# A graph-attention kernel on one core: one-hot tiles move from VectorE to ScalarE and GpSimd, and the scores are turned ahead of the sums

## The chip, the cores and the metric

The kernel runs on one core of a Trainium2 chip, as one program. The metric is the device time of one execution in microseconds (us), the median of several executions. Lower is better. A difference of about 1% is what a measurement of this kernel can tell from none.

## The reference

A network of two layers over 3125 nodes of 256 features and 50000 edges sorted by destination. Each layer has a graph attention, then a feed-forward part (in layer 0 eight routed experts, in layer 1 a capped MLP). The change touches only the attention, which for each layer and head is:

```
s   = einsum('ehd,ehd->eh', Q[dst], K[src] (+ 0.2*rel[type] in layer 0)) / sqrt(d)
ex  = exp(s - segment_max(s, dst)[dst])
out = segment_sum(ex[:, :, None] * V[src], dst) / segment_sum(ex, dst)
```

Layer 0 has 4 heads of 64, layer 1 has 8 heads of 32.

## The kernel before

Edges are sorted into groups of 256 that share a block of 128 destination nodes. A slot is 128 edges, one per partition. There are 440 slots (NS), a quad is 4 slots, a chunk is 16 slots or four quads (CHUNKS is 28, the last chunk is half filled). `stage_attention` runs once per layer and all engines work through the chunks in a software pipeline; the order on each queue is written out by hand, and semaphores tie the queues together.

GpSimd gathers each slot's key and value rows from DRAM into `ring`, a ring of 36 slots (L963). From slot 36 on a gather waits until TensorE has summed the pair of slots whose place it takes (`agg_done`, counted in pairs of slots). So the first quad of chunk k+2 takes the place of the last quad of chunk k-1, and the second quad of chunk k+2 that of the first quad of chunk k. Nothing else is queued on GpSimd in this stage.

VectorE makes the transposed one-hots `ohT` of half a chunk (L1004, in layer 0 one for the node and one for the relation type). TensorE uses them in `q_of_edges` to fetch each edge's query (`pQ`, L1280) and relation (`pR`, L1269, layer 0). Then, quad by quad, VectorE adds the relation to the key (L1018, layer 0), multiplies by the query (L1031) and sums over each head (L1040). Four quads on, TensorE turns the chunk's scores so that edges lie along the row (`turn_scores`, L1292), VectorE scans for segment maxima (`scans`, L1049 and L1052), TensorE turns them back (`turn_maxima`), and VectorE joins them across slots (`join`, L1072 to L1094), ending with the difference score minus maximum (L1094).

ScalarE waits for that difference, takes exponents (L1209), and scales the value rows (`weight`, L1240): all four quads of a chunk in layer 0, quads 1 and 3 in layer 1, where VectorE does quads 0 and 2 (L1124). Each quad also needs a one-hot tile `oh[j]` of 128 x 512 float32 that says which node of the block an edge goes to. Tiles 1 and 3 are made by ScalarE, in four Abs passes (L1226) and one Relu pass (L1229). Tiles 0 and 2 are made by VectorE in one comparison (L1114). TensorE multiplies `oh[j]` with the weighted values (`sums`, L1318), two slots to a pair, and VectorE adds each pair to the node block's sums (`accumulate`, L1138).

In iteration p VectorE works on the scores of chunk p, on the maxima of chunk e = p-1, and adds the sums of chunks e-1 and e. TensorE's queue in iteration p is q_of_edges(p,0); sums(e-1,1); sums(e-1,2); turn_scores(e); q_of_edges(p,1); turn_maxima(e); sums(e-1,3); q_of_edges(p,2); q_of_edges(p,3); sums(e,0). VectorE's scans(e) follow head_sums(p,0), and turn_scores(e) needs all head_sums of chunk e, the last of which ends iteration p-1.

Of the kernel before, what the change touches and what calls it, by code (L numbers as in the profile page):

```python
# [18 lines left out]
ALU = mybir.AluOpType  # L19
# [3 lines left out]
P = 128  # L23
# [11 lines left out]
NS = 2 * NG  # L35
QUAD = 4
SPC = 16
# [3 lines left out]
RING = 36  # L41
# [816 lines left out]
def stage_attention(nc, c, sem, dram, layer):  # L858
# [9 lines left out]
    CQ = SPC // QUAD  # L868
    RQ = RING // QUAD
    TABLES = 2 if layer == 0 else 1  # L870
    SCALAR_WEIGHTS = (0, 1, 2, 3) if layer == 0 else (1, 3)
    SCALAR_ONEHOTS = (1, 3)
    with ExitStack() as ctx:
        def sb(name, shape, dt):
            return ctx.enter_context(nc.sbuf_tensor(T + name, shape, dt))
# [59 lines left out]
        def quad_live(k, j):  # L935
            return 0 <= k < CHUNKS and CQ * k + j < QUADS
# [19 lines left out]
        with nc.Block() as block:  # L956

            @block.gpsimd
            def _(pool):
                for sl in range(NS):  # L960
                    if sl >= RING and sl % 2 == 0:
                        pool.wait_ge(agg_done, (sl - RING) // 2 + 1)
                    nc.gpsimd.indirect_dma_start(  # L963
                        out=ring[:, sl % RING, 0:2 * D], out_offset=None, in_=dram.kv,
                        in_offset=bass.IndirectOffsetOnAxis(ap=c.other[:, sl:sl + 1], axis=0)
                    ).then_inc(gathered[sl // QUAD % RQ], 16)
# [28 lines left out]
            def _(dve):  # L995
                def make_ohT(hh):
                    if hh >= 2 * CHUNKS:
                        return
                    u = hh % 2
                    dve.wait_ge(rows_in[u], (hh // 2 + 1) * 16 * TABLES)  # L1000
                    if hh >= 2:
                        dve.wait_ge(q_ready, min((hh - 1) * HALF // 2, PAIRS))
                    for k in range(TABLES):
                        ins = nc.vector.tensor_scalar(ohT[u][:, k, :], rows[u][:, k, :], c.lane[:, 0:1], None,  # L1004
                                                      ALU.is_equal)
                    ins.then_inc(ohT_made, 1)

                def keys_of(gq):
                    return ring[:, place(gq), 0:D]
# [95 lines left out]
                        nc.vector.tensor_tensor(a, a, alpha[:, :].unsqueeze(2).broadcast_to([P, H, n]),  # L1105
                                                ALU.mult).then_inc(rescaled, 1)

                def onehot(k, j):
                    if not quad_live(k, j) or j in SCALAR_ONEHOTS:
                        return  # L1110
                    gq = CQ * k + j
                    if k:
                        dve.wait_ge(agg_done, 2 * (gq - CQ) + 2)
                    nc.vector.tensor_tensor(oh[j][:, :, :], c.iota[:, :].unsqueeze(1).broadcast_to([P, QUAD, P]),  # L1114
                                            c.low[:, QUAD * gq:QUAD * gq + QUAD].unsqueeze(2).broadcast_to([P, QUAD, P]),
                                            ALU.is_equal).then_inc(oh_made[j], 1)

                def weight(k, j):
                    if not quad_live(k, j) or j in SCALAR_WEIGHTS:
                        return  # L1120
# [31 lines left out]
                for p in range(CHUNKS + 2):  # L1152
                    e = p - 1
                    if p < CHUNKS:
                        make_ohT(2 * p + 1)
                    relations(p, 0)
                    accumulate(e - 1, 1, 0)
                    product(p, 0)
                    accumulate(e - 1, 1, 1)
                    head_sums(p, 0)  # L1160
                    scans(e)
                    relations(p, 1)
                    accumulate(e - 1, 2, 0)
                    product(p, 1)
                    accumulate(e - 1, 2, 1)
                    head_sums(p, 1)
                    join(e)
                    if p < CHUNKS:
                        make_ohT(2 * p + 2)
                    relations(p, 2)  # L1170
                    onehot(e, 0)
                    accumulate(e - 1, 3, 0)
                    weight(e, 0)
                    product(p, 2)
                    accumulate(e - 1, 3, 1)
                    head_sums(p, 2)
                    rescale(e)
                    onehot(e, 2)
                    relations(p, 3)
                    accumulate(e, 0, 0)  # L1180
                    product(p, 3)
                    accumulate(e, 0, 1)
                    head_sums(p, 3)
                    weight(e, 2)
# [3 lines left out]
            def _(act):  # L1188
                def spread_flags(k):
                    if not 0 <= k < CHUNKS:  # L1190
                        return
                    if k >= 2:
                        act.wait_ge(diff_done, k - 1)
                    for u in range(2):
                        last = nc.scalar.activation(flags[k % 2][:, u, :, :],
                                                    c.scan[:, u, k, :].unsqueeze(1).broadcast_to([P, H, G]), ACT.Copy)
                    last.then_inc(flagged, 1)

                def exponents(k):
                    if not 0 <= k < CHUNKS:  # L1200
                        return
                    n, r = live_slots(k), k * SPC % RING
                    act.wait_ge(diff_done, k + 1)
                    if k * SPC + n > RING:
                        act.wait_ge(agg_done, (k * SPC + n - RING) // 2)
                    runs = [(0, n)] if r + n <= RING else [(0, RING - r), (RING - r, n)]
                    for lo, hi in runs:
                        to = (r + lo) % RING
                        last = nc.scalar.activation(ring[:, to:to + hi - lo, 2 * D:2 * D + H],  # L1209
                                                    diff[:, :, lo:hi].rearrange("p h s -> p s h"), ACT.Exp)  # L1210
                    last.then_inc(exp_done, 1)
                    if k:
                        act.wait_ge(dropped, k)
                        if k >= 2:
                            act.wait_ge(rescaled, 2 * (k - 1))
                        nc.scalar.activation(alpha[:, :], drop[:, :], ACT.Exp,
                                             scale=c.cross[:, k:k + 1]).then_inc(alpha_done, 1)
# [26 lines left out]
                aways = Steps(act, oh_away)  # L1244
                spread_flags(0)
                for k in range(CHUNKS):
                    exponents(k)
                    spread_flags(k + 1)
                    for j in range(CQ):
                        onehot(k, j)  # L1250
                        weight(k, j)

            @block.tensor
            def _(pe):
# [69 lines left out]
                for p in range(CHUNKS + 2):  # L1324
                    e = p - 1
                    q_of_edges(p, 0)
                    sums(e - 1, 1)
                    sums(e - 1, 2)
                    turn_scores(e)
                    q_of_edges(p, 1)  # L1330
                    turn_maxima(e)
                    sums(e - 1, 3)
                    q_of_edges(p, 2)
                    q_of_edges(p, 3)
                    sums(e, 0)
# [957 lines left out]
```

## Time and profile before

| | us |
|---|---|
| median of 3 runs | 2650.21 (2643.07 to 2661.84) |
| the profiled execution's own time | 2656.94 |
| its span in the trace | 2655.2 |
| gathers of layer 0, first start to last start | 259.9 to 920.8 |
| gathers of layer 1, first start to last start | 1651.2 to 2277.3 |

The busy time of an engine is an average over stages with very different limits, so the two attention stages are read by themselves. A stretch from 330 to 930 us lies in layer 0's attention, one from 1740 to 2260 us in layer 1's.

### The profile page before, as it was taken

How to read it: one execution, taken by the hardware profiler on the slowest of the kernel's cores; microseconds unless marked ns; L12 is line 12 of the kernel's file. 1: busy time of each engine (PE TensorE's matmuls, PEld its weight loads, DVE VectorE, ACT ScalarE, POOL GpSimd, SP SyncE). 2: the span in 40 equal slices, each digit the busy share in tenths (PEclk: the TensorE clock that was granted, in tenths of full speed). 3: DMA queues.
4: the chain of work that ended last, by engine and by line, in shares of the span. 5: the costliest groups of instructions: out<-in, count | busy, mean ns of one | idle time of the engine just before them, and what ended most of it. 6: DMA issues, size and time to landing. Idle time of an engine off the chain costs nothing. (4 is left out here: it accounts for less than half of the span.)

```text
span 2655.2 us, 38924 instructions
## 1 busy us (share of the span) xinstructions
PE 1815.6 (68%) x8961; PEld 1217.6 (46%) x8961; DVE 1941.0 (73%) x3898; ACT 1354.2 (51%) x4961; POOL 1004.3 (38%) x1064
## 2 busy tenths in 40 slices
PE   4991677777777644327999137677777777667998
PEld 1440455555555432214666014455555555444655
DVE  5658899999999848517453778798888988660591
ACT  1230388888887854412222112477778877724222
POOL 1330766666666500030000410767666666202000
PEclk9895799999999978558999569898889888877899
DMA  2110877777777801113221113777777777410001
GB/s 75 43 52 27 250 217 214 224 224 221 214 218 220 182 26 36 64 67 122 99 99 58 52 49 109 235 213 204 208 204 204 208 205 200 77 38 0 25 10 39
DMA packets 153532, 347.17 MB, mean 131 GB/s; under 512 B 32005, under 2 KB 64326, under 8 KB 152710
## 3 DMA queue, kind: packets, MB, share of 16 engines
q0 software_dynamic: 72800, 237.30, 31.1%
q1 hardware_dynamic: 80549, 107.76, 13.3%
q8 instruction: 75, 1.23, 0.2%
q14 instruction: 108, 0.88, 0.1%
HBM read 315.79 MB, written 29.17 MB: 130 GB/s over the span
## 5 line engine op out<-in xcount | busy, mean ns | idle before, releaser
L963 POOL DMA_INDIRECT L_att_ring<-kv_table,other_node x880 | 863.8, 982 | 597.4 <-issue 236.4
L1240 ACT ACTIVATE L_att_ring<-L_att_ring 128x64 f32<-128x64 f32 (+1 forms) x3520 | 805.8, 319 | 0.0
L1318 PE MATMUL L_att_pA<-L_att_ring,L_att_oh 128*128 128x260 f32 (+1 forms) x1760 | 521.6, 445 | 269.9 <-ACT L_att_ring L1240 94.0
L1318 PEld LDWEIGHTS L_att_pA<-L_att_ring,L_att_oh 128*128 128x128 f32 x1760 | 363.6, 219 | 392.9 <-issue 333.4
L1280 PE MATMUL L_att_pQ<-q_place,L_att_ohT 128*128 x2640 | 381.1, 291 | 46.9 <-issue 27.3
L1280 PEld LDWEIGHTS L_att_pQ<-q_place,L_att_ohT 128*128 128x128 bf16 x2640 | 253.2, 103 | 150.5 <-issue 95.1
L1031 DVE TENSOR_TENSOR L_att_ring<-L_att_pQ,L_att_ring 128x1024 f32<-128x1024 f32 x220 | 266.7, 1212 | 14.2 <-DMA L_att_ring<-kv_table,other_node 10.0
L1040 DVE TENSOR_REDUCE L_att_s<-L_att_ring 128x16 f32<-128x1024 f32 (+1 forms) x220 | 265.7, 1208 | 0.5
L1138 DVE TENSOR_TENSOR sums<-L_att_pA,sums 128x260 f32 (+1 forms) x440 | 185.0, 420 | 74.2 <-PE L_att_pA L1318 60.7
L1209 ACT ACTIVATE L_att_ring<-L_att_diff 128x64 f32<-128x64 f32 (+5 forms) x74 | 22.1, 321 | 320.3 <-DVE L_att_diff L1094 320.3
L1894 POOL DMA_INDIRECT combine_y<-expert_out,place x25 | 40.3, 1611 | 306.5 <-PEq L1886 296.1
L1018 DVE TENSOR_TENSOR L_att_ring<-L_att_ring,L_att_pR 128x1024 f32<-128x1024 f32 x110 | 132.7, 1206 | 16.3 <-DMA L_att_ring<-kv_table,other_node 16.3
L1226 ACT ACTIVATE L_att_oh<-iota,low_of_node 128x128 f32<-128x128 f32 x440 | 138.9, 386 | 0.0
L1269 PE MATMUL L_att_pR<-rel_parts,L_att_ohT 64*128 64x64 bf16 x1320 | 60.4, 196 | 103.2 <-DVE L_att_ring L1018 85.5
L1807 PE MATMUL experts_pH<-experts_xT,experts_w 128*128 128x512 f32 x256 | 115.7, 608 | 4.8 <-ACT experts_xT L1832 4.8
L1817 PE MATMUL experts_pY<-experts_w,experts_hT 128*128 128x256 f32 x512 | 112.4, 380 | 3.4 <-ACT experts_hT L1837 3.4
L1269 PEld LDWEIGHTS L_att_pR<-rel_parts,L_att_ohT 64*128 64x128 bf16 x1320 | 47.5, 98 | 140.1 <-DVE L_att_ring L1018 72.2
L1817 PEld LDWEIGHTS experts_pY<-experts_w,experts_hT 128*128 128x128 f32 x512 | 96.7, 190 | 19.3 <-ACT experts_hT L1837 6.6
L1832 ACT ACTIVATE experts_xT<-experts_pX 128x512 f32<-128x512 f32 x16 | 9.6, 597 | 173.4 <-PE experts_pX L1795 173.4
L2138 PE MATMUL last_pH<-last_hT,last_w 128*128 (+2 forms) x224 | 93.0, 568 | 2.9 <-ACT last_gT L2099 2.4
L2147 PE MATMUL last_pY<-last_w,last_gT 128*128 128x256 f32 x400 | 93.0, 386 | 0.0
L1837 ACT ACTIVATE experts_hT<-experts_pH,b1T 128x512 f32<-128x512 f32 x64 | 44.0, 687 | 82.7 <-PE experts_pH L1807 82.7
(385 smaller groups left out, 2758.3 us busy)
## 6 DMA issues: line engine op xcount, KB each, us to landing
L_att_rows<-low_of_edge SPq DMA_DIRECT2D x112, 256.0 KB
experts_w<-in_L_ffn_w SPq DMA_DIRECT2D x16, 1024.0 KB
L_att_rows<-type_of_edge SPq DMA_DIRECT2D x56, 256.0 KB
L_att_ring<-kv_table,other_node POOLq DMA_INDIRECT x880
kv_table<-L_qkv SPq DMA_DIRECT2D x52, 256.0 KB, 2.0
L_att_starts<-segment_starts SPq DMA_DIRECT2D x336, 4.0 KB
expert_in<-gate_zeros SPq DMA_DIRECT2D x4, 1024.0 KB
experts_x<-expert_in SPq DMA_DIRECT2D x8, 512.0 KB
```

Of the source, the lines that this page charges most:

```text
L963: nc.gpsimd.indirect_dma_start(out=ring[:, sl % RING, 0:2 * D], out_offset=None, in_=dram.kv, in_offset=bass.IndirectOffsetOnAxis(ap=c.oth ...
L1018: nc.vector.tensor_tensor(keys, keys, pR[:, :, :].unsqueeze(2).broadcast_to([P, QUAD, H, HD]), ALU.add).then_inc(added, 1)
L1031: nc.vector.tensor_tensor(keys, pQ[gq % 2][:, :, :], keys, ALU.mult).then_inc(prod_done, 1)
L1040: nc.vector.tensor_reduce(s[k % 2][:, :, QUAD * j:QUAD * j + QUAD].rearrange("p h s -> p s h"), by_heads(keys_of(gq)), AX.X, ALU.add).then ...
L1138: nc.vector.tensor_tensor(row, pA[gp % 2][:, :], row, ALU.add).then_inc(acc_done, 1)
L1226: aways(nc.scalar.activation(oh[j][:, i, :], c.iota[:, :], ACT.Abs, scale=-1.0, bias=c.low[:, QUAD * gq + i:QUAD * gq + i + 1]))
L1240: last = nc.scalar.activation(v, v, ACT.Copy, scale=ring[:, i, 2 * D + h:2 * D + h + 1])
L1269: last = nc.tensor.matmul(pR[:, i, :], ohT[hh % 2][0:NREL, 1, lanes], c.rel[:, part, :], start=part == 0, stop=part == 2)
L1280: last = nc.tensor.matmul(pQ[gq % 2][:, 2 * a + i, :], ohT[hh % 2][:, 0, lanes], c.q[:, bass.ds(b, 1), part, :].rearrange("p o d -> p (o d)"),
L1318: last = nc.tensor.matmul(pA[gp % 2][:, :], oh[j][:, i, :], ring[:, gq % RQ * QUAD + i, D:2 * D + H], start=i % 2 == 0, stop=i % 2 == 1)
L1807: last = nc.tensor.matmul(pH[f % 2][:, :], w1[u][:, k, f * P:(f + 1) * P], xT[:, k, :], start=k == 0, stop=k == C2 - 1)
L1817: last = nc.tensor.matmul(pY[a // 2][:, a % 2, :], hT[:, f, a * P:(a + 1) * P], w2[u][:, f, :], start=f == 0, stop=f == FC - 1)
```

## The change

It has four parts.

1. The one-hot tile of quad 0 is made by ScalarE in both layers, as those of quads 1 and 3 are. The tiles of quads 0 and 1 of a chunk, and the flags of the next chunk, are queued ahead of the chunk's exponents, which wait for the difference.
2. The tile of quad 2 is made by GpSimd, in four comparisons of 128 x 128 with one column each, queued between its gathers: ahead of the first gather of the quad eight quads on from the chunk's first (slot 32 + 16k for chunk k). VectorE makes no such tile any more.
3. VectorE makes its transposed one-hots of half a chunk in one instruction instead of one per table (layer 0; in layer 1 there is one table anyway).
4. On TensorE turn_scores(e) is queued ahead of sums(e-1,1) and sums(e-1,2), not behind them.

```diff
-    SCALAR_ONEHOTS = (1, 3)
+    SCALAR_ONEHOTS = (0, 1, 3)
+    POOL_ONEHOTS = (2,)
...
             def _(pool):
-                for sl in range(NS):
+                def onehot(k, j):
+                    if not quad_live(k, j):
+                        return
+                    gq = CQ * k + j
+                    if k:
+                        pool.wait_ge(agg_done, 2 * (gq - CQ) + 2)
+                    for i in range(QUAD):
+                        at = QUAD * gq + i
+                        last = nc.gpsimd.tensor_scalar(oh[j][:, i, :], c.iota[:, :], c.low[:, at:at + 1], None,
+                                                       ALU.is_equal)
+                    last.then_inc(oh_made[j], 1)
+
+                for sl in range(NS + SPC):
+                    for j in POOL_ONEHOTS:
+                        k, at = divmod(sl + SPC - QUAD * (j + 1) - RING, SPC)
+                        if at == 0:
+                            onehot(k, j)
+                    if sl >= NS:
+                        continue
                     if sl >= RING and sl % 2 == 0:
                         pool.wait_ge(agg_done, (sl - RING) // 2 + 1)
...
-                    for k in range(TABLES):
-                        ins = nc.vector.tensor_scalar(ohT[u][:, k, :], rows[u][:, k, :], c.lane[:, 0:1], None,
-                                                      ALU.is_equal)
-                    ins.then_inc(ohT_made, 1)
+                    nc.vector.tensor_scalar(ohT[u][:, :, :], rows[u][:, :, :], c.lane[:, 0:1], None,
+                                            ALU.is_equal).then_inc(ohT_made, 1)
...
-                    onehot(e, 0)
                     accumulate(e - 1, 3, 0)
...
                     rescale(e)
-                    onehot(e, 2)
                     relations(p, 3)
...
                 for k in range(CHUNKS):
+                    onehot(k, 0)
+                    onehot(k, 1)
+                    spread_flags(k + 1)
                     exponents(k)
-                    spread_flags(k + 1)
                     for j in range(CQ):
-                        onehot(k, j)
+                        if j > 1:
+                            onehot(k, j)
                         weight(k, j)
...
                     q_of_edges(p, 0)
+                    turn_scores(e)
                     sums(e - 1, 1)
                     sums(e - 1, 2)
-                    turn_scores(e)
                     q_of_edges(p, 1)
```

## Rows read from the trace of the kernel before

**Rows 1.** The page: busy time and share of the span.

```profile
PE 1815.6 (68%) x8961; PEld 1217.6 (46%) x8961; DVE 1941.0 (73%) x3898; ACT 1354.2 (51%) x4961; POOL 1004.3 (38%) x1064
```

**Rows 2.** Line 1094 alone in the stretches 330:930 and 1740:2260 (first, last start).

```profile
L1094 DVE TENSOR_TENSOR L_att_diff<-L_att_s,L_att_end_maxima x24: 224/224/226, 352.2 to 908.0; 128x64 f32<-128x64 f32 x24
...
L1094 DVE TENSOR_TENSOR L_att_diff<-L_att_s,L_att_end_maxima x22: 291/291/293, 1758.0 to 2244.6; 128x128 f32<-128x128 f32 x22
```

**Rows 3.** Busy time of the engines (PE, PEld, DVE, ACT, POOL) in the two stretches.

```profile
330.00:930.00 600.00, 435.05 (x3291) 317.82 (x3291) 557.65 (x1005) 491.00 (x1952) 374.00 (x389) 0.95 0.76 215
...
1740.00:2260.00 520.00, 380.21 (x1917) 275.01 (x1916) 465.35 (x827) 410.71 (x1768) 358.02 (x359) 0.90 0.72 205
```

**Rows 4.** The gathers, line 963, by layer: durations and idle time before them.

```profile
L963 POOL DMA_INDIRECT L_att_ring<-kv_table,other_node x440: 940/946/1683, 259.9 to 920.8; - x147
...
  PE L_att_pA L1318: 119.6, 53
...
L963 POOL DMA_INDIRECT L_att_ring<-kv_table,other_node x440: 940/946/1779, 1651.2 to 2277.3; - x147
...
  PE L_att_pA L1318: 69.2, 49
```

**Rows 5.** Timeline of VectorE, layer 0 (start, us, line, idle before).

```profile
617.46 0.88 DVE L1004 TENSOR_SCALAR L_att_ohT<-L_att_rows,place_of_lane 128x1024 bf16<-128x1024 bf16 x2
...
618.25 1.22 DVE L1018 TENSOR_TENSOR L_att_ring<-L_att_ring,L_att_pR 128x1024 f32<-128x1024 f32 x1
619.38 0.69 DVE L1114 TENSOR_TENSOR L_att_oh<-iota,low_of_node 128x512 f32<-128x512 f32 x1
619.99 0.42 DVE L1138 TENSOR_TENSOR sums<-L_att_pA,sums 128x260 f32 x1
...
634.06 0.41 DVE L1049 TENSOR_TENSOR_SCAN L_att_running_max<-L_att_starts,L_att_pM 64x128 f32<-64x128 bf16 x1 [1.14 <-PE L_att_pM L1292]
```

**Rows 6.** Timeline of TensorE, layer 0: sums and turned scores.

```profile
631.85 1.99 PE L1318 MATMUL L_att_pA<-L_att_ring,L_att_oh 128*128 128x260 f32 x8 [1.83 <-DVE sums L1138]
633.68 0.27 PE L1292 MATMUL L_att_pM<-ident,L_att_s 128*64 128x128 f32 x1
```

**Rows 7.** Timeline of ScalarE, layer 0.

```profile
622.19 1.26 ACT L1226 ACTIVATE L_att_oh<-iota,low_of_node 128x128 f32<-128x128 f32 x4
...
624.02 7.73 ACT L1240 ACTIVATE L_att_ring<-L_att_ring 128x64 f32<-128x64 f32 x32
...
641.61 0.31 ACT L1209 ACTIVATE L_att_ring<-L_att_diff 128x64 f32<-128x64 f32 x1 [4.21 <-DVE L_att_diff L1094]
```

**Rows 8.** Waits of VectorE in layer 1, stretch 1740:2260 (us in total, times, longest).

```profile
DVE sums L1138 <- PE L_att_pA L1318: 25.0, 33, 1.6
DVE L_att_running_max L1049 <- PE L_att_pS L1292: 13.6, 22, 1.5
```

**Rows 9.** Timeline of GpSimd, layer 0: gathers at work, and one that waits.

```profile
617.72 1.04 POOL L963 DMA_INDIRECT L_att_ring<-kv_table,other_node  x1 [0.30 <-issue]
619.07 0.95 POOL L963 DMA_INDIRECT L_att_ring<-kv_table,other_node  x1 [0.31 <-issue]
623.77 1.05 POOL L963 DMA_INDIRECT L_att_ring<-kv_table,other_node  x1 [3.76 <-PE L_att_pA L1318]
```

**Rows 10.** Timeline of GpSimd in other stages: its compute instructions.

```profile
4.05 0.29 POOL L137 CAST iota<-q_place 128x128 f32<-128x128 int32 x1
...
29.72 0.40 POOL L591 TENSOR_SCALAR L_rel_in<-L_rel_in 64x64 f32<-64x64 f32 x1 [25.25 <-DMA L_rel_in<-in_L_gnn_rel_w]
30.18 0.23 POOL L592 CAST rel_parts<-L_rel_in 64x64 bf16<-64x64 f32 x1
30.49 0.30 POOL L593 TENSOR_TENSOR L_rel_rest<-L_rel_in,rel_parts 64x64 f32<-64x64 f32 x1
...
51.27 0.67 POOL L600 TENSOR_TENSOR L_rest<-L_qkv,q_place 128x256 f32<-128x256 f32 x1 [19.81 <-ACT L_qkv L647]
52.01 0.40 POOL L601 CAST q_place<-L_rest 128x256 bf16<-128x256 f32 x1
```

**Rows 11.** Timeline of layer 1: a gather of GpSimd beside VectorE's weights.

```profile
1922.82 1.77 POOL L963 DMA_INDIRECT L_att_ring<-kv_table,other_node  x1 [0.30 <-issue]
...
1922.56 1.22 DVE L1124 TENSOR_TENSOR L_att_ring<-L_att_ring 128x1024 f32<-128x1024 f32 x1
```

More of the change, by code:

```diff
@@ L1106, in rescale @@
                                                 ALU.mult).then_inc(rescaled, 1)
[L1108 to L1116, printed above, removed]
                 def weight(k, j):
```

## The prediction

> **What bounds the kernel now.** The page comes first: VectorE is the busiest engine at 73% of the span, GpSimd shows 38% [rows 1]. That is an average over ten stages, so I go to the stage that changes. The difference of line 1094 falls once per chunk and clocks the pipeline. In layer 0 it falls 24 times from 352.2 to 908.0, 23 intervals of 24.17 us; in layer 1 22 times from 1758.0 to 2244.6, 21 intervals of 23.17 us [rows 2]. Busy time by stretch gives what each engine needs of that. In layer 0 VectorE is busy 557.65 of 600 us, ScalarE 491.00; in layer 1 465.35 and 410.71 of 520 [rows 3]. So in layer 0 VectorE sets the pace (22.5 us of 24.17) and ScalarE needs 491.00/600 x 24.17 = 19.8 us.
>
> GpSimd looks half idle, and it is not. A gather is 0.95 us with 0.30 us of issue ahead of it, and starts 1.25 us after the last one (also [rows 9]: 617.72, 619.07, the first of them stretched to 1.04). Sixteen of these are 20.0 us per chunk. The 440 gathers of layer 0 run from 259.9 to 921.8 (920.8 plus one gather), 661.9 us, of which the waits for TensorE are 119.6 less the 0.30 us of issue in each of 53, so 103.7; the work is 558.2 us, 1.269 per slot or 20.3 per chunk. In layer 1 the run is 627.1 us, the true waits 69.2 - 49 x 0.30 = 54.5, the work 572.6 us, or 20.8 per chunk [rows 4]. GpSimd's slack is thus 103.7 us in the one layer and 54.5 in the other: 3.8 and 2.0 us per chunk. This is the number on which the change turns.
>
> **VectorE's side.** Removed are two one-hot tiles per chunk. The tile starts at 619.38 and the next instruction at 619.99, so 0.61 each (its 0.69 overlaps the next), 1.2 us per chunk [rows 5]. Turned scores ahead of the sums: the scan waits 1.14 us for them, since the transpose starts at 633.68 right behind sums that began at 631.85 after a wait of 1.83 for VectorE's own additions [rows 5, 6]. Behind q_of_edges alone it is ready in time, so 1.1 us goes in layer 0; in layer 1 the same wait is 13.6 us in 22 chunks, 0.6 each [rows 8]. What is queued behind the moved transpose is sums(e-1,1): it now waits for the last head_sums of chunk e, some 0.3 to 0.5 us, while the addition that reads it stands more than 1.9 us behind that head_sums (two ohT, 0.79, and line 1018, 1.13 [rows 5]). I cost it at nothing; without that cover it would be 0.4 us per chunk. Two ohT instructions as one: the pair takes 618.25 - 617.46 = 0.79 us [rows 5], one start-up less saves some 0.08, twice per chunk, 0.15 us in layer 0. Its bounds are 0 and 0.2 if the rate per element stays. VectorE's demand becomes 24.17 - 1.2 - 1.1 - 0.15 = 21.7 us in layer 0. In layer 1 also the waits for sums (25.0 us, 1.1 per chunk [rows 8]) mostly go, since ScalarE starts the weights of quad 1 directly after the exponents, about 1.8 us earlier: 23.17 - 1.2 - 0.6 - 0.9 = 20.5.
>
> **ScalarE's side.** One tile is 624.02 - 622.19 = 1.83 us. It is idle 4.21 us before the exponents, and the tiles of quads 0 and 1 are now made in that idle time [rows 7]. Demand in layer 0: 19.8 + 1.8 = 21.6 us, as much as VectorE's 21.7; in layer 1, 18.3 + 1.8 = 20.1. Moving the flags ahead costs nothing, for join reads them a chunk later. The new waits of the tiles for agg_done are for sums of the previous chunk, released before ScalarE gets there.
>
> **GpSimd's side.** Added are four comparisons per chunk, X us together, in 27 chunks, 26 of them ahead of the last gather. Every later gather is queued behind them, and VectorE's keys behind those. Their own wait (agg_done of quad 2 one chunk back, count 8k-2) is below that of the gather they stand before (8k-1), so it adds nothing. The trace has no such comparison on GpSimd; the nearest rows bound it. The only TENSOR_SCALAR, 64 columns, took 0.40 us, 0.46 start to start with a semaphore between (29.72 to 30.18) [rows 10]. Without the semaphore and with the slope of the casts (0.23 for 64 columns, 0.29 for 128) 128 columns would be about 0.40 start to start, X = 1.6. The other end takes all beyond a common fixed part as slope: a cast and a two-input sum of 64 columns are 0.23 and 0.30, the sum of 256 is 0.67, so some 0.16 is fixed; (0.40 - 0.16)/64 per column gives 0.63 for 128, 0.57 start to start, X = 2.3. A ceiling is the two-input instruction of 256 columns, 0.74 start to start, X = 3.0. None can be below nothing. I take 0.5 each, between the first two, and 0.1 for changing over: X = 2.1.
>
> **The sum.** With GpSimd never idle after the start (some 3 us remain, slot 36 waits for the first sums), layer 0's gathers take 558.2 + 3 + 26X, against 661.9: -100.7 + 26X. With X = 2.1 that is -46. Its period is 20.3 + 2.1 = 22.4, above the 21.7 of the other two, so GpSimd is the bound there and they fit. Layer 1's take 572.6 + 3 + 26X + 8 against 627.1: -43.5 + 26X = +11. The 8 us are for more collisions: a gather beside VectorE's weights took 1.77 us instead of 0.95 [rows 11], now GpSimd has no idle time in which such a meeting is free, and 0.3 us per chunk is a third of one. The drain behind the last gather is 4 us shorter per layer, as VectorE has removed work there too. Together (-100.7 - 43.5 - 8) + 52X = -152.2 + 109.2 = -43. I allow 3 us for friction between three engines within 0.8 us of each other in layer 0: -40. The profiled execution took 2656.9 us, span 2655.2 and 1.7 around it, so 2617 on its scale; it lies 6.7 above the median of the runs shown, and on theirs it is 2650.2 - 40 = 2610.
>
> **A rule against this change.** In the trace a gather that starts inside VectorE's two-input multiplication of 1.22 us is held to 1.77 [rows 11]. The Trainium skill, SBUF - State Buffer, section Who interferes with whom, says that a VectorE instruction with two SBUF inputs and a GpSimd instruction that reads SBUF exclude each other for a whole instruction; the comparisons read SBUF, so they would be held by the weights, the join and the rescaling, and hold them. The row agrees in kind.
>
> **The rivals.** (a) The comparisons are cheap, X = 1.6 or less. Then layer 0 is bound by ScalarE and VectorE at 21.7 to 21.9: (24.17 - 21.8) x 26 + 4 = -66, and layer 1 gets -43.5 + 42 - 4 = -6; 2650 - 72 = 2578. For it: the casts' slope. (b) The slower side: a comparison costs 0.95 us start to start, because the per-edge column is fetched anew in each of the four and the instruction has no fast path, X = 3.8. Then -152 + 198 = +46, 2696. All of it comes from GpSimd's queue: layer 0 is level (-3), layer 1, with its smaller slack, pays +50. It decides from X = 2.9, where the sum is zero; the kernel is slower by over 1% from X = 3.4. For it: the one TENSOR_SCALAR row is already the slowest of its size. Against: 256 columns of two inputs took 0.74. (c) The gain is eaten by exclusion. If a held comparison or gather costs one 0.82 us stretch (1.77 - 0.95) per chunk [rows 11], that is 53 x 0.8 = 42 us, less the 8 already counted: 2610 + 34 = 2644, no change. For it: join and rescaling have two SBUF inputs as well. Against: a comparison is short, and VectorE's long instructions of layer 0 read one operand from PSUM. (d) The merged ohT falls off its fast rate. At the rate of line 1018, 1.13 us for 1024 columns, 2048 would take 2.3 us instead of 0.79, 3.0 more per chunk in layer 0, so the whole gain is lost, about 2650.
>
> **How the numbers follow.** The forecast (X from 1.8 to 2.5, 2595 to 2631) 0.50; (a) 0.13; (b) 0.15; (c) 0.17; (d) 0.05. The range takes (a), the forecast and (c) with X up to 3.1: 2578 to 2662, which leaves out most of (b) and a little of (a) and (d). About 1% is what a measurement of this kernel can tell from none: faster than 2624 means X below 2.4, which is (a) and 0.42 of the forecast, 0.55; within 1% the rest of the forecast, (c), (d) and the lower part of (b), 0.28; slower 0.17.
>
> **What would show it.** The comparisons' start-to-start time on GpSimd, 0.5 us; GpSimd's waits for TensorE near nothing in both layers; the gathers' run about 616 us in layer 0 and 638 in layer 1; periods of line 1094 of 22.4 and about 23.2; line 1018 waiting for gathers, not line 1049 for turned scores; ScalarE's idle time before the exponents about 1 us in layer 0. The forecast is wrong if GpSimd still waits for TensorE in layer 0 (then X was small, or the pipeline's loop over the ring is the bound), or if gathers of 1.7 us become common.

## The result

| | median us | runs | ratio to the kernel before |
|---|---|---|---|
| before | 2647.65 | 20 | |
| changed | 2659.9 | 20 | 1.0048, 95% interval 1.0031 to 1.0065 |

The kernel became 12 us slower, 0.5%. That is less than the 1% named above, though the interval, from 20 runs of each, leaves out equality. The forecast was 40 us faster, 2610. The time lies just inside the range (upper end 2662), on the other side of no change. The profiled execution of the changed kernel took 2677.9 us (span 2676.2), 18 above its median, and 9 us of that lie ahead of layer 0's attention, where nothing was changed (the first gather starts at 268.9, not 259.9). So the two profiles are compared by stretches and by the time per chunk, not by their spans.

The page of the changed kernel, busy time of each engine and its share:

```profile
PE 1857.8 (69%) x8961; PEld 1219.3 (46%) x8961; DVE 1887.6 (71%) x3732; ACT 1455.0 (54%) x5241; POOL 1155.4 (43%) x1280
```

The line of the difference, now 1111, in layer 0 and then in layer 1 (ns min/median/max, first and last start):

```profile
L1111 DVE TENSOR_TENSOR L_att_diff<-L_att_s,L_att_end_maxima x25: 224/286/294, 335.9 to 915.7; 128x64 f32<-128x64 f32 x25
...
L1111 DVE TENSOR_TENSOR L_att_diff<-L_att_s,L_att_end_maxima x22: 291/291/453, 1763.9 to 2267.1; 128x128 f32<-128x128 f32 x22
```

Its engines in layer 0's stretch (busy us and instructions of PE, PEld, DVE, ACT, POOL; granted clock, DMA share, GB/s):

```profile
330.00:930.00 600.00, 470.79 (x3313) 333.06 (x3313) 536.73 (x917) 532.90 (x2065) 441.90 (x495) 0.89 0.73 216
```

The gathers, now line 982, in layer 0 and then in layer 1, each with what they waited for (us, times):

```profile
L982 POOL DMA_INDIRECT L_att_ring<-kv_table,other_node x440: 940/946/1377, 268.9 to 926.3; - x147
...
  PE L_att_pA L1326: 53.9, 51
...
L982 POOL DMA_INDIRECT L_att_ring<-kv_table,other_node x440: 942/947/2069, 1653.3 to 2305.0; - x147
...
  PE L_att_pA L1326: 11.2, 38
```

Against [rows 1] VectorE lost 53 us of work and GpSimd gained 151. Against [rows 2] the period of layer 0 is (915.7 - 335.9)/24 = 24.16 us, the same to 0.01; that of layer 1 is (2267.1 - 1763.9)/21 = 23.96, up 0.8. So in layer 0 all the work taken from VectorE bought nothing, and in layer 1 GpSimd's new work is paid for wherever it exceeds the 2.0 us per chunk that GpSimd had waited before.

The gathers tell the two cases apart, against [rows 4]. In layer 1 GpSimd no longer waits for TensorE (11.2 us, all of it the 0.30 us of issue in 38 of them): it is the bound, as forecast. In layer 0 it still waits 53.9 - 51 x 0.30 = 38.6 us. That was named ahead as the sign that the forecast is wrong, with the pipeline's loop over the ring as one of two causes.

### The profile page after: what moved, and what is told of

Read it like the earlier page. It is cut to its first block and busy times, and to the rows that moved or that the text cites. A ratio compares the mean times of both kernels' runs of the same rounds, so it can differ in the third digit from the quotient of the medians.

```text
span 2676.2 us, 39254 instructions
## 1 busy us (share of the span) xinstructions
PE 1857.8 (69%) x8961; PEld 1219.3 (46%) x8961; DVE 1887.6 (71%) x3732; ACT 1455.0 (54%) x5241; POOL 1155.4 (43%) x1280
## 5 line engine op out<-in xcount | busy, mean ns | idle before, releaser
L1326 PE MATMUL L_att_pA<-L_att_ring,L_att_oh 128*128 128x260 f32 (+1 forms) x1760 | 537.0, 449 | 241.3 <-DVE sums L1145 127.6
L1326 PEld LDWEIGHTS L_att_pA<-L_att_ring,L_att_oh 128*128 128x128 f32 x1760 | 355.1, 218 | 369.8 <-issue 317.7
L1288 PE MATMUL L_att_pQ<-q_place,L_att_ohT 128*128 x2640 | 399.3, 300 | 45.4 <-issue 24.2
L1288 PEld LDWEIGHTS L_att_pQ<-q_place,L_att_ohT 128*128 128x128 bf16 x2640 | 261.0, 106 | 161.6 <-issue 97.2
L1231 ACT ACTIVATE L_att_oh<-iota,low_of_node 128x128 f32<-128x128 f32 x664 | 209.6, 387 | 0.0
L969 POOL TENSOR_SCALAR L_att_oh<-iota,low_of_node 128x128 f32<-128x128 f32 x216 | 151.3, 713 | 14.7 <-PE L_att_pA L1326 12.9
L1234 ACT ACTIVATE L_att_oh<-L_att_oh 128x512 f32<-128x512 f32 x166 | 104.6, 630 | 5.2
```

Of the source, the lines that this page charges most:

```text
L969: last = nc.gpsimd.tensor_scalar(oh[j][:, i, :], c.iota[:, :], c.low[:, at:at + 1], None, ALU.is_equal)
L1231: aways(nc.scalar.activation(oh[j][:, i, :], c.iota[:, :], ACT.Abs, scale=-1.0, bias=c.low[:, QUAD * gq + i:QUAD * gq + i + 1]))
L1288: last = nc.tensor.matmul(pQ[gq % 2][:, 2 * a + i, :], ohT[hh % 2][:, 0, lanes], c.q[:, bass.ds(b, 1), part, :].rearrange("p o d -> p (o d)"),
L1326: last = nc.tensor.matmul(pA[gp % 2][:, :], oh[j][:, i, :], ring[:, gq % RQ * QUAD + i, D:2 * D + H], start=i % 2 == 0, stop=i % 2 == 1)
```

## Where layer 0 goes: a round trip over the ring

One chunk of the changed kernel, followed through all engines (the timeline of the changed kernel; columns are start, duration, engine, line, operation and, in brackets, idle time before and what ended it).

```profile
608.57 0.94 POOL L982 DMA_INDIRECT L_att_ring<-kv_table,other_node  x1 [2.10 <-PE L_att_pA L1326]
...
612.55 0.94 POOL L982 DMA_INDIRECT L_att_ring<-kv_table,other_node  x1 [0.30 <-issue]
...
618.68 1.22 DVE L1035 TENSOR_TENSOR L_att_ring<-L_att_ring,L_att_pR 128x1024 f32<-128x1024 f32 x1 [1.73 <-DMA L_att_ring<-kv_table,other_node]
...
626.01 0.29 DVE L1111 TENSOR_TENSOR L_att_diff<-L_att_s,L_att_end_maxima 128x64 f32<-128x64 f32 x1
...
626.34 0.40 ACT L1214 ACTIVATE L_att_ring<-L_att_diff 128x32 f32<-128x32 f32 x2 [2.82 <-DVE L_att_diff L1111]
...
630.90 1.99 PE L1326 MATMUL L_att_pA<-L_att_ring,L_att_oh 128*128 128x260 f32 x8
...
632.29 0.94 POOL L982 DMA_INDIRECT L_att_ring<-kv_table,other_node  x1 [1.45 <-PE L_att_pA L1326]
```

Read it as a circle. Sums of quad 0 of chunk k free the ring places of quad 1 of chunk k+2 (608.57). The fourth of its gathers starts at 612.55, and its rows are there at 618.68, where VectorE waited 1.73 us for them. Line 1035 of quad 1 stands in VectorE's queue ahead of the join of chunk k+1, so the difference falls at 626.01. ScalarE, which had waited 2.82 us, takes exponents and weights, TensorE sums at 630.90, and at 632.29 the next quad 1 can be gathered. The circle takes 632.29 - 608.57 = 23.7 us and comes round once per chunk: 4.0 for the gathers, 6.1 from the start of the last one to its rows in use, 7.3 on VectorE, 0.3, 4.6 on ScalarE, 1.4 on TensorE. No engine on it is full, every one waits for the one ahead. The leg of ScalarE has a second branch beside it: TensorE fetches the queries of quad 3 ahead of these sums. In the chunk shown both end within 0.1 us of each other (ScalarE's scaling of quad 0 at 630.80, the fetch at 630.87); in 13 of 20 chunks in the middle of the layer the sums start 0.4 to 0.9 us behind ScalarE, right behind that fetch.

The same places in the timeline of the kernel before:

```profile
599.57 1.16 POOL L963 DMA_INDIRECT L_att_ring<-kv_table,other_node  x1 [3.58 <-PE L_att_pA L1318]
...
603.53 0.96 POOL L963 DMA_INDIRECT L_att_ring<-kv_table,other_node  x1 [0.31 <-issue]
...
610.64 1.19 DVE L1018 TENSOR_TENSOR L_att_ring<-L_att_ring,L_att_pR 128x1024 f32<-128x1024 f32 x1
```

Here line 1018 comes 7.1 us behind the start of the fourth gather and does not wait (it does so for quad 1 in 4 of 21 chunks). Over 85 quads of each kernel's layer 0 (the first 16 and the last 9 left out) the keys of quad 1 were taken 6.87 us (median) behind that start in the kernel before. In the changed one VectorE had to wait for quad 1 in 20 of 21 chunks, and all its waits in this stretch but one are for quad 1; when it waited, the rows came 6.4 us (median, 4.9 to 7.3) behind it. So the kernel before was about half a microsecond per chunk away from being held by this trip.

## The experiments

Time per chunk is from line 1111 (1094 in kernels without the new code above it), from its 4th start in a layer to its 26th, divided by 22. Ratios are to the kernel before, run on the same chip beside each kernel.

| kernel | layer 0 | layer 1 | median us | ratio, 95% interval |
|---|---|---|---|---|
| before | 24.13 | 23.24 | | |
| changed | 24.15 | 24.12 | 2659.9 | 1.0048 (1.0031 to 1.0065) |
| e1: tile 2 on VectorE | 23.43 | 21.60 | 2587.8 | 0.9762 (0.9746 to 0.9778) |
| e2: join early | 23.10 | 23.63 | 2625.3 | 0.9912 (0.9896 to 0.9929) |
| e3: 40 slots in layer 0 | 22.94 | 24.19 | 2640.2 | 0.9970 (0.9952 to 0.9987) |
| e4: half rows | 23.49 | 24.03 | 2646.5, one run | |
| e5: e1 and e2 | 23.94 | 23.59 | 2636.4 | 0.9945 (0.9928 to 0.9961) |
| e6: e1 and e3 | 22.19 | 21.48 | 2561.2 | 0.9670 (0.9654 to 0.9686) |
| e7: GpSimd's tile alone | 25.04 | 24.45 | 2701.3 | 1.0177 (1.0144 to 1.0209) |
| e8: turned scores first alone | 23.92 | 22.98 | 2634.8 | 0.9950 (0.9935 to 0.9965) |
| e9: before with 40 slots | 23.99 | 23.23 | 2645.9 | 0.9994 (0.9973 to 1.0014) |
| e10: ScalarE's tile alone | 23.54 | 21.57 | 2587.8 | 0.9773 (0.9756 to 0.9789) |
| e11: comparisons a quad later | 23.46 | 23.59 | 2642.8 | 0.9987 (0.9971 to 1.0002) |

**e1. Tile 2 back on VectorE.**

```diff
-    POOL_ONEHOTS = (2,)
+    POOL_ONEHOTS = ()
...
                     rescale(e)
+                    onehot(e, 2)
                     relations(p, 3)
```

> The changed kernel with the tile of quad 2 back on VectorE, nothing added on GpSimd. Theory A (layer 0 is held by the round trip over the ring: sums of quad 0, four gathers, their landing, line 1018, join, exponents, weights of quad 0, sums of quad 0 one chunk on): GpSimd's comparisons are not in that trip, so layer 0 keeps 24.0 to 24.2 us per chunk; layer 1, held by GpSimd's queue, falls from 23.96 to 21.5 to 22.3; together some 45 us less, about 2615. Theory B (the comparisons hold both layers): layer 0 falls to VectorE's 22.3 as well, about 2570. Theory C (exclusion between VectorE and GpSimd stretches the join): layer 0 falls by 0.5 to 1 us per chunk.

Layer 1 fell by 2.5 us per chunk to 21.60, in the range of theory A. Layer 0 fell by 0.7 to 23.43, which neither A (24.0 to 24.2) nor B (22.3) had, and theory C (0.5 to 1 us) did: the comparisons lengthen the trip by way of the join, as e7 and e11 show. The whole gain, 72 us, is more than A's 45. So the tile on GpSimd cost 72 us of a kernel that would otherwise have gained 60. What remains in layer 0 at 23.43, C alone does not say; e6 does.

**e2. The join ahead of quad 1's work.**

```diff
                     accumulate(e - 1, 1, 0)
+                    scans(e)
                     product(p, 0)
                     accumulate(e - 1, 1, 1)
                     head_sums(p, 0)
-                    scans(e)
+                    join(e)
                     relations(p, 1)
...
                     sums(e - 1, 1)
+                    turn_maxima(e)
                     sums(e - 1, 2)
                     q_of_edges(p, 1)
-                    turn_maxima(e)
```

> The changed kernel with the scans one step earlier and the join ahead of quad 1's work, turn_maxima behind sums(e-1,1): the difference no longer stands behind the keys of quad 1, so the trip over the ring takes two chunks. Theory A: layer 0 falls from 24.16 to GpSimd's work of about 22.5 us per chunk, 40 to 45 us less, about 2618; layer 1 stays at 24 (GpSimd). Theories B and C: layer 0 unchanged within 0.3, the time within 10 us of the changed kernel, or above it by waits for the turned maxima.

Layer 0 fell by 1.05 us per chunk with all of GpSimd's work still there, and GpSimd stopped waiting for TensorE; B and C had it unchanged within 0.3. It ended at 23.1, not 22.5, because GpSimd's own work turned out to be 23 (the run of its gathers in layer 0 is 632 us, its waits 4 of them). The 35 us less fall short of A's 40 to 45. The comparisons no longer meet the join here, which took 2.46 us again; so the exclusion, at most 0.5 us of the 1.05, does not account for the fall alone. Layer 1 fell by 0.5, where A had it stay.

**e3. A ring of 40 slots in layer 0.** The tiles lie in the place of x, which layer 0 has unchanged from the input.

```diff
+    RING = 40 if layer == 0 else 36
...
+        if layer == 0:
+            oh = [c.x[:, 2 * j:2 * j + 2, :].rearrange("p t (a b) -> p (t a) b", b=P) for j in range(CQ)]
...
+                if layer == 0:
+                    sp.wait_ge(agg_done, PAIRS)
+                    sp.dma_start(c.x[:, 0:8, :], x_in[0:8 * P, :].rearrange("(t p) d -> p t d", p=P)).then_inc(x_back, 16)
```

> The changed kernel with a ring of 40 slots in layer 0 (36 in layer 1): each gather waits for sums one quad earlier. The one-hot tiles lie in the space of x, which is loaded again from the input behind the last sums (about 5 us). Theory A: layer 0 falls to about 22.5 us per chunk, VectorE's waits for gathers and GpSimd's waits for TensorE both go, about 2620 with the reload. Theories B and C: layer 0 stays at 24.16 and the kernel is up to 5 us slower.

No instruction of the loop is changed, only how far GpSimd may run ahead, and layer 0 fell by 1.2 us per chunk, to less than the 23.43 of e1, which has no comparisons at all. GpSimd's waits, stretch 350 to 850 (us in total, times, longest), of the changed kernel:

```profile
POOL L_att_ring L982 <- issue: 85.7, 291, 0.3
POOL L_att_ring L982 <- PE L_att_pA L1326: 42.1, 42, 2.9
```

And of this one:

```profile
POOL L_att_ring L986 <- issue: 97.5, 328, 0.3
POOL L_att_ring L986 <- PE L_att_pA L1334: 6.5, 23, 0.3
```

6.5 us in 23 is nothing but the 0.30 us of issue: now GpSimd is the bound in layer 0 too, at 22.9 us per chunk. VectorE still waits for gathers (21.9 us in 500), where A had those waits go, and the time is 20 us above A's 2620; 0.4 us per chunk more than A's 22.5 is somewhat over half of that, and the rest was not followed up.

**e4. Half rows.** The gathers fetch 256 values instead of 512 from the table seen as rows of half the length. Left out are the values of the edges (a constant 1 stands in their place) and the right rows.

```diff
-                        out=ring[:, sl % RING, 0:2 * D], out_offset=None, in_=dram.kv,
+                        out=ring[:, sl % RING, 0:D], out_offset=None,
+                        in_=dram.kv.rearrange("r (u d) -> (r u) d", u=2),
```

> The changed kernel with gathers of half a row (the keys' half of a row of the halved table; the values are a constant 1), so the transfer is half as long while GpSimd's instructions are as long as before. Left out: the gathered values, and the right rows. Theory A: landing is shorter by 1 to 2 us and layer 0 falls from 24.16 by as much, to 22.5 to 23.2, layer 1 stays near 23.9 since GpSimd's queue holds it. Theory B: both stay.

When VectorE waited, the rows came 5.1 us (median of 21) behind the start of the fourth gather instead of 6.4, and the period fell by 0.66: the landing is a leg of the trip, though not all of the 1.3 us came back, and 23.49 lies above the 22.5 to 23.2 expected. The table behind e11 shows where it went: TensorE comes to the sums of quad 0 later. VectorE still waited for quad 1 in 21 of 21 chunks. Layer 1 stayed.

**e7. GpSimd's tile alone,** in the kernel before.

```diff
+    POOL_ONEHOTS = (2,)
...
                     rescale(e)
-                    onehot(e, 2)
                     relations(p, 3)
```

with GpSimd's loop as in the change.

> The kernel before with the tile of quad 2 on GpSimd and nothing else changed. Trip and queue theory: layer 0 stays at 24.1 within 0.3 us per chunk although VectorE has 0.6 less to do, since the trip is as long; layer 1 goes from 23.24 to GpSimd's work of 23.9 to 24.3; together 15 to 30 us slower. If VectorE's work held layer 0, it falls to 23.5 and the kernel is level.

Worse than either expectation, by 51 us where 15 to 30 were expected: 25.04 in layer 0, where VectorE had 0.6 less to do. Three of VectorE's lines, stretch 350 to 850, in the kernel before (busy us, mean ns of one, idle us ahead): the product, and two instructions of the join.

```profile
L1031 DVE TENSOR_TENSOR L_att_ring<-L_att_pQ,L_att_ring 128x1024 f32<-128x1024 f32 x83 | 100.2, 1208 | 0.0
...
L1077 DVE TENSOR_TENSOR L_att_neighbours<-L_att_ends_in_order,slot_links 128x128 f32<-128x128 f32 x21 | 6.1, 292 | 0.7
...
L1079 DVE TENSOR_TENSOR L_att_end_maxima<-L_att_neighbours,L_att_ends_in_order 128x64 f32<-128x64 f32 x21 | 4.7, 226 | 0.7
```

The same three in e7:

```profile
L1050 DVE TENSOR_TENSOR L_att_ring<-L_att_pQ,L_att_ring 128x1024 f32<-128x1024 f32 x81 | 98.2, 1212 | 0.0
...
L1096 DVE TENSOR_TENSOR L_att_neighbours<-L_att_ends_in_order,slot_links 128x128 f32<-128x128 f32 x20 | 8.7, 436 | 0.7
...
L1098 DVE TENSOR_TENSOR L_att_end_maxima<-L_att_neighbours,L_att_ends_in_order 128x64 f32<-128x64 f32 x20 | 8.6, 429 | 0.7
```

The product, with one operand in PSUM, is as fast as before. Two instructions of the join, both operands in SBUF, are 0.14 and 0.20 us slower each: the comparisons are at work just then. In the changed kernel a join between 622.75 (line 1089) and 626.01 took 3.26 us, and one at 645.65 to 648.19, which no comparison met, 2.54. Over 20 chunks the join takes 2.94 us on the mean in the changed kernel and 2.93 in e7, against 2.47 before and 2.48 in e1. This 0.46 lies on the trip, and it is most of the 0.7 that e1 got back. The rest of e7's 0.9 is not taken apart here: VectorE's waits per chunk grew by 0.3 for gathers, 0.3 for turned scores and 0.2 for sums.

**e8. Turned scores first, alone.**

```diff
+                    turn_scores(e)
                     sums(e - 1, 1)
                     sums(e - 1, 2)
-                    turn_scores(e)
```

> The kernel before with turn_scores(e) ahead of sums(e-1,1) and nothing else changed. My forecast gave it 1.1 us per chunk in layer 0 and 0.6 in layer 1, together 45 us. Trip theory: layer 0's trip holds the 1.1 us wait's place only in part (scans are inside it only through VectorE's order), so 0 to 0.5 us per chunk in layer 0 and 0.5 in layer 1: 10 to 25 us faster.

13 us, in the range of the trip theory: the scan's wait is gone in both layers, but it gave 0.2 us per chunk of the 1.1 in layer 0 and 0.26 of the 0.6 in layer 1. VectorE gets to quad 1 earlier and waits there for its keys (12.9 us in 11 waits, stretch 350 to 850).

**e10. ScalarE's tile alone:** tile 0 on ScalarE and ScalarE's new order, nothing else.

```diff
-    SCALAR_ONEHOTS = (1, 3)
+    SCALAR_ONEHOTS = (0, 1, 3)
...
+                    onehot(k, 0)
+                    onehot(k, 1)
+                    spread_flags(k + 1)
                     exponents(k)
-                    spread_flags(k + 1)
```

> The kernel before with only the tile of quad 0 on ScalarE and ScalarE's new order. VectorE has 0.6 us less to do per chunk. Trip theory: the trip also gets shorter by nothing in layer 0 (weights of quad 0 started at once before, too), so layer 0 falls by 0.3 to 0.6 only, to 23.5 to 23.8; in layer 1 quad 1's weights start 1.8 us earlier and TensorE's sums with them, 23.24 to about 22.2; together 35 us, about 2615.

60 us, where 35 were expected; the difference is mostly layer 1 (21.57, not 22.2), and why layer 1 fell further was not tested. e10 is level with e1, which has the turned scores and the single ohT besides. So this one part is worth all that the three parts without GpSimd are worth together. The expectation also had the trip unchanged. It became 0.3 us shorter: the flags stood between the exponents and the weights of quad 0, and from the exponents' start to the end of those weights it is 4.37 us on the mean instead of 4.65.

**e6 and e9. 40 slots with e1's and with the kernel before.**

> Tile of quad 2 on VectorE and 40 slots in layer 0's ring. Trip theory: layer 0 at 22.3 to 22.6 us per chunk like the join early, layer 1 unchanged at 21.6, about 2567 with 5 us for loading x again. If something else than the ring held layer 0 at 23.43, it stays there.

> The kernel before with 40 slots in layer 0's ring and nothing else changed (tiles in the space of x, loaded again). Control for the trip theory: before the change VectorE's own work and its wait for turned scores hold layer 0, the keys of quad 1 are about 0.5 us early, so a longer ring gives at most 0.1 to 0.2 us per chunk: 24.0, the time level within 5 us. If the ring held the kernel before as it holds the changed one, layer 0 falls to 23.5 or below, 15 us or more.

This pair, with e1, settles that the ring holds layer 0 once VectorE has less to do. The longer ring gives the kernel before 0.14 us per chunk, for VectorE's work holds that one. It gives e1 1.24, since e1's VectorE was held by the ring. In e6 VectorE waits for no gather at all in layer 0. From the waits of all engines, stretch 350 to 850 (us in total, times, longest), these two are the only ones of ScalarE and VectorE:

```profile
ACT L_att_ring L1234 <- DVE L_att_diff L1120: 13.3, 22, 1.0
...
DVE sums L1164 <- PE L_att_pA L1346: 1.3, 3, 0.4
```

22.19 us is VectorE's own time (busy 491.5 of 500 us); the forecast's 21.7 plus the 0.6 of the tile it keeps is 22.3. e6, at 2561.2 us, is the fastest kernel here: 3.3% under the one before.

**e5. Tile on VectorE and the join early.**

> Tile of quad 2 on VectorE and the join early, both edits of the two runs before together. If the trip over the ring and GpSimd's queue are the two bounds and nothing else is, layer 0 falls from 23.43 (tile on VectorE alone) and 23.10 (join early alone) to VectorE's own work, 22.3 to 22.6 us per chunk; layer 1 stays at 21.3 to 21.7; about 2562. If the join early costs VectorE a wait for the turned maxima, layer 1 rises to 22 or more and the time stays above 2580.

A miss. The two edits do not add, the kernel is 48 us slower than e1. VectorE waits for TensorE's relations and queries (23.1 and 11.1 us in 500 us of layer 0) that it never waited for in e1, since TensorE now stands at turn_maxima and at sums ahead of q_of_edges. Most of the loss is in layer 1, 23.59 against 21.60, where VectorE waits 40.6 us in 500 for queries and the granted clock of TensorE is 0.80 on the mean against 0.92 in e1; which of the two is cause and which effect is not separated. In e2 the same order gained. Why it costs less there was not followed up, and the gain of e2 is therefore weaker evidence for the trip than e3, e6 and e9.

**e11. The comparisons a quad later,** where GpSimd waits for sums of quad 0.

```diff
-                        if at == 0:
+                        if at == QUAD:
                             onehot(k, j)
```

> The changed kernel with GpSimd's four comparisons one quad later, ahead of the gather that waits for sums of quad 0, where GpSimd was idle 1.5 to 2 us in layer 0, and away from VectorE's join. Trip and exclusion theory: the join is no longer stretched by 0.7 us, the gathers ahead of the comparisons land earlier; but the comparisons (2.3 us) outlast the idle time and then stand in the trip itself, so layer 0 moves by less than 0.5 either way; layer 1, held by GpSimd's queue, falls by what the exclusion cost, 0.4 to 0.8 us per chunk, 10 to 20 us in all. If exclusion costs nothing, layer 1 stays at 24.1.

17 us faster than the change as made. Layer 0 fell by 0.7, more than the 0.5 expected, and layer 1 by 0.5, as expected: the place of the same four instructions is worth 0.6%. Layer 0 is at 23.46, e1's time, with all of GpSimd's new work in it. The two instructions of the join, stretch 350 to 850, in the changed kernel:

```profile
L1096 DVE TENSOR_TENSOR L_att_end_maxima<-L_att_neighbours,L_att_ends_in_order 128x64 f32<-128x64 f32 x21 | 8.4, 399 | 0.7
L1094 DVE TENSOR_TENSOR L_att_neighbours<-L_att_ends_in_order,slot_links 128x128 f32<-128x128 f32 x21 | 8.3, 397 | 0.7
```

And in e11:

```profile
L1094 DVE TENSOR_TENSOR L_att_neighbours<-L_att_ends_in_order,slot_links 128x128 f32<-128x128 f32 x21 | 6.2, 293 | 0.7
...
L1096 DVE TENSOR_TENSOR L_att_end_maxima<-L_att_neighbours,L_att_ends_in_order 128x64 f32<-128x64 f32 x21 | 4.7, 225 | 0.7
```

So what the comparisons cost in layer 0 goes when they no longer meet the join. The legs of the trip, in us, means over 20 chunks in the middle of layer 0:

| leg | before | changed | e1 | e11 | e4 |
|---|---|---|---|---|---|
| first gather of quad 1 to the fourth | 3.81 | 3.88 | 3.84 | 3.90 | 3.97 |
| fourth gather to the addition of the relation | 6.88 | 6.26 | 6.24 | 6.38 | 5.14 |
| from there to the join | 4.05 | 4.07 | 4.07 | 4.07 | 4.07 |
| join, up to the difference | 2.47 | 2.94 | 2.48 | 2.48 | 2.83 |
| difference to the end of quad 0's weights | 4.91 | 4.68 | 4.63 | 4.63 | 4.70 |
| from there to the next gather, by way of the sums | 1.97 | 2.22 | 2.12 | 1.95 | 2.72 |
| sum | 24.09 | 24.05 | 23.37 | 23.42 | 23.42 |

The kernel before has slack in the second leg, where its keys lie ready.

## Layer 1: GpSimd's queue, and exclusion

The undisturbed price shows in layer 0's timeline: the last gather ahead of the comparisons and the first behind them start at 622.55 and 626.04, 3.49 us apart instead of 1.25, so X = 2.24. In layer 1 it is more. From the timeline of the changed kernel, GpSimd's instructions and VectorE's weights of quads 0 and 2 (line 1131):

```profile
1931.63 1.00 POOL L982 DMA_INDIRECT L_att_ring<-kv_table,other_node  x1 [0.30 <-issue]
...
1932.42 1.22 DVE L1131 TENSOR_TENSOR L_att_ring<-L_att_ring 128x1024 f32<-128x1024 f32 x1
1932.66 3.21 POOL L969 TENSOR_SCALAR L_att_oh<-iota,low_of_node 128x128 f32<-128x128 f32 x4
...
1936.03 1.02 POOL L982 DMA_INDIRECT L_att_ring<-kv_table,other_node  x1 [0.17 <-issue]
...
1939.83 1.21 DVE L1131 TENSOR_TENSOR L_att_ring<-L_att_ring 128x1024 f32<-128x1024 f32 x1
1939.88 1.99 POOL L982 DMA_INDIRECT L_att_ring<-kv_table,other_node  x1 [0.30 <-issue]
```

The four comparisons took 3.21 us here against 2.35 undisturbed, and the gather that started 0.05 us behind VectorE's second multiplication took 1.99 instead of 0.95. GpSimd's work over the layer is the run of gathers without its waits, 652.7 us, against 572.6 before: 80 us in 26 chunks, 3.1 each. In e2, where the join and the weights fall elsewhere, a comparison of layer 1 takes 0.66 us on the mean instead of 0.81 (stretch 1740 to 2240), and in e11 0.76 with a period 0.5 shorter.

The Trainium skill, SBUF - State Buffer, section Who interferes with whom, has VectorE instructions with two SBUF inputs and GpSimd instructions that read SBUF exclude each other, and those with one operand in PSUM not. Both halves agree with the trace of the changed kernel in layer 1: the 24 comparisons that ran mostly beside VectorE's multiplication of the weights (two SBUF inputs) took 1.30 us on the mean, the 19 beside its product (one operand in PSUM) 0.60. The gathers that started inside the weights took 1.46 on the mean (22 of them), inside the product 0.95 (86).

## Why the prediction was wrong

- **What GpSimd's slack is**: right as a number, wrong as a meaning. The 103.7 us of waits in layer 0 were counted as room for 26X. They are the end of the trip: GpSimd waits there for the sums, and having more to do elsewhere in the chunk does not bring the sums sooner.
- **The comparisons**: sized nearly right. 0.59 us start to start (0.60 long, median of 108) and 2.24 per chunk undisturbed, against 0.5 and X = 2.1; the single TENSOR_SCALAR row, extended by slope, had given 0.63 long and 0.57 start to start. The slope of the casts, 1.6, was too low.
- **"With GpSimd never idle after the start" in layer 0**: this is the step that failed. The run of gathers took 658.3 us, not 616; 619.7 of it is work, 7 more than forecast, and 38.6 is waiting for TensorE, forecast as 3. With it went "GpSimd is the bound there and they fit". The trip needed a term that stood nowhere in the sum, the 6.4 us from the start of a quad's last gather to its keys. A row of the kernel before would have given it: quad 0's last gather starts at 263.88 and line 1018 starts on it at 270.41, after waiting. Nor was VectorE's queue order used: line 1018 of quad 1 stands ahead of the join, which makes the trip one chunk long. The sign "line 1018 waiting for gathers" came, but from this trip and not from a full GpSimd.
- **VectorE to 21.7, ScalarE to 21.6**: right as demands (e6: 22.19 with one tile more, ScalarE idle 0.6 us per chunk). The period could not follow below the trip, 24.1 here and 23.4 without the stretched join.
- **Turned scores first, 1.1 and 0.6 us per chunk**: the waits went, the time mostly did not (e8: 0.2 and 0.26).
- **One ohT**: 0.66 us from its start to that of line 1035 (601.85 to 602.51), against 0.79, so 0.13 saved instead of 0.08. The rival that it falls off its rate is out.
- **Layer 1, +11 us**: the sign and the bound were right, the size 26: X with exclusion is 3.1 per chunk, not 2.1 + 0.3. Rival (c) named this mechanism, at 0.8 per chunk; it is 0.8 there, and 0.5 in layer 0 by way of the join.
- **VectorE's 20.5 in layer 1 without GpSimd**: not reached, 21.6 in e1 and e10, with VectorE busy 462 and 458 of 500 us. What holds it there was not tested.

Of the rivals, (a), (b) and (d) are out. What happened is the forecast's price together with (c) and a trip that no rival priced; it stands only among the signs, as "the pipeline's loop over the ring".

## What to carry to other kernels

Idle time of an engine ahead of a wait on a ring is not room for work until the trip is added up: from the release of a buffer over its refill, its landing and every instruction queued ahead of the one that releases it again. Add it up before moving work, with the landing time from a row where the consumer waited; if it is close to the period, lengthen the ring first (here 8 KB per partition turned 2588 us into 2561) and place work only then. Test the parts of a change one by one: here the first alone gave 2.3%, the third and fourth nothing on top of it (e1 against e10; the fourth by itself gave 0.5%), and the second cost 72 us.

## What the runs showed of the hardware

- Rows of an indirect gather of 128 x 2 KB, fourth of four issued 1.25 us apart with the 16 DMA engines 72 to 77% busy, were usable 6.4 us (median) behind the instruction's start; with rows of half the length 5.1, and 4.1 (median of the 14 times that VectorE waited) for the quad behind the pause that the comparisons make (e2, quad 0).
- The Trainium skill, DMA: Bandwidth & Descriptors, section Latency and other measured facts, puts the first byte of a DMA issued from GpSimd at about 1 us. The last byte of a gather in a busy queue is what a consumer waits for, and here the measurement is several times that.
- A GpSimd comparison of 128 x 128 float32 with one column takes 0.60 us, a tile of four 2.35; VectorE's tile of the same size takes 0.61 in all.
- The granted clock of TensorE in layer 0 was 0.95 of full speed on the mean in [rows 3] and 0.89 in the changed kernel. From 621.2 to 624.0 us it was 0.50, the lower of the two levels, and a matmul of the sums took 0.64 us; from 631.0 to 632.9 it was 1.00, and one took 0.38. Its part in the trip is small, at most 0.25 us: the leg from the end of the weights to the next gather, in which the sums lie, is 1.97 us in the kernel before and 2.22 in the changed one.
